# A two-layer kernel on one core: the passage from stage 1 to stage 2

## The chip, the cores and the metric

The kernel runs on one core of one Trainium2 chip. The metric is the device time of the whole program in microseconds (us). The engines of the core are TensorE (PE, its weight loads are PEld), VectorE (DVE), ScalarE (ACT), GpSimd (POOL) and SyncE (SP), which here only issues DMAs. Engines run on their own and meet at semaphores.

## The reference

The input x is 4 images of 128x128 pixels and 128 channels. Two layers are added to it, each on a group-normalised input:

```python
# layer 0
gate_A = sigmoid(conv(gate_A_kernel, xn));  gate_B = sigmoid(conv(gate_B_kernel, xn))   # 7x7, circular, per channel
a = A_kernel_on_grid * gate_A               # not zero only in the 7x7 corner of each image
b = conv(B_kernel, xn) * gate_B
# 8 steps of h = sigmoid(-a) * h + sigmoid(a) * softplus(b), from h = 0
h_final @ W_out + b_out                     # and x = x + this
# layer 1: 2-D LSTM over the 128x128 grid of gn(x), five gates; x = x + its h
```

Outside the corner a is 0, so that the eight steps give softplus(b) times a constant, `PLAIN` = 1 - 1/256. In the corner they give softplus(b) times a factor that depends on sigmoid(a): this is the corner factor.

## The kernel before

The program has three stages, each a block of its own; between two blocks all engines meet at a barrier.

**Stage 1** goes through 32 groups of 4 channels. For each group SP loads x tiles (2.3 MB, `x_in`, 4 slots) and the Toeplitz form of the convolution kernels (0.5 MB, `toep`, 3 slots). DVE and PE compute mean and variance; POOL turns the variance into a reciprocal root and normalises the tiles in place. PE convolves (L274), ACT takes the sigmoid of the gate (L310), DVE multiplies (L372, four a group), takes the absolute value (L382), ACT computes exp and ln (L315, L317), DVE adds to the softplus (L387), and SP stores 1 MB to `conv_scratch` (L199). Softplus runs one group behind: exp and ln of group g-1 lie on ACT between the second and the third sigmoid of group g. SP also stores the group's mean and reciprocal root, 8 numbers, to `stats_scratch` (L196), and loads pieces of the skewed second image into `skewed_last` (L231, the last in group 30); the end of that tile holds the LSTM weights and other side data until group 25. A few DVE operations a group (`extra`) sum the corner's convolution, `corner_conv` (128x196), and prepare LSTM weights (`largest_weights` in group 19).

Stage 1 ends when SP has waited for all stores to land. **Stage 2** multiplies by `W_out` and adds the residual. It has 64 chunks: 16 for each of 4 images. SP loads, for each chunk, 512 KB of `conv_scratch` into `h_in` and (but for the second image, whose x is in `skewed_last`) 512 KB of x into `xr_in`, with a ring of 4 slots each. In most chunks POOL corrects a few corner pixels by the factor (three small operations, L687 to L691), then PE multiplies (L660, L662) and adds the residual of a half through the identity (L664); DVE (L799) or ACT (L717) writes the half chunk to the skewed image and DVE takes its statistics (L783). ACT stores finished images to `out` while the next is computed.

Before the first chunk, stage 2 has a chain of small steps: SP loads the statistics back, broadcast over partitions (`gn`, L625), then W_out, the group mean matrix and b_out, then the first four chunks. DVE scales W_out (L754), shifts and scales `corner_conv` by the statistics (L758, L761), ACT takes a sigmoid (L701), DVE multiplies by the kernel (L767), ACT takes two sigmoids (L704, L705), DVE computes the factor (L771 to L776). POOL's first correction waits for the factor, PE's first product for POOL.

**Stage 3** is the LSTM, diagonal by diagonal: 490 steps, each with matmuls into `gates_ps`, activations to `gates`, and DVE work into `kept`, `cell` and `h_rows`. The order on each engine is the order of the code; nothing is scheduled by a planner.

## Time and profile before

| | |
|---|---|
| median of 3 runs | 2035.3 us (2034.33 to 2038.38) |
| the profiled execution: its own time | 2036.65 us |
| its span, first to last instruction | 2034.8 us |
| PE busy in the span | 1839.5 us, 90% |
| DVE busy | 1668.2 us, 82% |
| ACT busy | 1303.6 us, 64% |
| POOL busy | 295.5 us, 15% |
| mean granted TensorE clock | 0.956 of full speed |
| moved by DMA | 334.73 MB, mean 164 GB/s |

Stage 1 is about the first 514 us, stage 2 lies from 518 to 764 us, stage 3 is the rest. The busy shares are means over the three, which have different limits, so a change at one border is read from the rows around it.

### The profile page before, as it was taken

The numbers are of one execution on the slowest core, as the hardware profiler recorded it, in microseconds if no ns is written. First come the engines' busy times: TensorE is split into PE (matmuls) and PEld (weight loads), VectorE is DVE, ScalarE is ACT, GpSimd is POOL, SyncE is SP. The second block draws the span as 40 slices with busy tenths as digits, with TensorE's granted clock in tenths as the row PEclk, the third lists the DMA queues.
The fourth block names the chain that finished last, engine by engine and source line by source line (L and its number), as shares of the span: only waits on it lengthen the run. The fifth ranks groups of instructions, "written<-read, shape, count | busy, mean of one in ns | idle before, by whom it ended". The sixth has DMA issues, their size and how long they took to land.

```text
span 2034.8 us, 50237 instructions
## 1 busy us (share of the span) xinstructions
PE 1839.5 (90%) x20185; PEld 1405.1 (69%) x20185; DVE 1668.2 (82%) x4904; ACT 1303.6 (64%) x2931; POOL 295.5 (15%) x386
## 2 busy tenths in 40 slices
PE   6999999998678774899999999999999999999984
PEld 2444444443223324789999989988899899999873
DVE  4899988876687764788887899999999987888874
ACT  2777676766314424677777767666666677777763
POOL 3344343432111111000000000000000000000000
PEclk9999999999799985899999999999999999999995
DMA  7677878663889989665634333333322334335446
GB/s 303 260 284 275 314 285 307 258 250 130 286 321 385 384 307 234 115 121 96 115 74 76 79 81 84 84 81 79 73 49 59 67 76 86 68 59 106 70 84 114
DMA packets 220091, 334.73 MB, mean 164 GB/s; under 512 B 134352, under 2 KB 171600, under 8 KB 215248
## 3 DMA queue, kind: packets, MB, share of 16 engines
q1 hardware_dynamic: 196048, 239.49, 35.6%
q0 software_dynamic: 16896, 66.85, 17.9%
q10 hardware_dynamic: 6912, 25.17, 3.1%
q8 instruction: 158, 2.59, 0.5%
q14 instruction: 77, 0.63, 0.1%
...
## 4 chain that ended last, share of the span: by engine, by line
PE 27%; DVE 25%; ACT 5%; issue 3%; SPq 1%; POOL 0%; DMA 0%; DVEq 0%; ACTq 0%
PE gates_ps L1089 19%; DVE kept L1214 5%; ACT tanh_c L1191 4%; DVE cell L1232 4%; DVE h_rows L1251 3%; PE gates_ps L1114 3%; DVE h_split L1263 3%; DVE kept_sum L1219 3%; PE gates_ps L1097 3%; DVE new L1225 3%; PE gates_ps L1110 2%; DVE hsum L1278 2%; DVE h_split L1254 2%; SPq L1034 1%; DVE h_split L1242 1%
## 5 line engine op out<-in xcount | busy, mean ns | idle before, releaser
L1089 PE MATMUL gates_ps<-x_split,gate_w_split 128*128 128x26 f16 (+48 forms) x7350 | 525.0, 222 | 15.2 <-issue 12.1
L1089 PEld LDWEIGHTS gates_ps<-x_split,gate_w_split 128*128 128x128 f16 x7350 | 457.9, 98 | 21.6 <-issue 12.6
L274 PE MATMUL conv_ps<-x_in,toep 128*128 128x512 f32 x1024 | 459.7, 602 | 8.9 <-POOL x_in L253 8.3
L1089 PE MATMUL gates_ps<-h_split,gate_w_split 128*128 128x22 f16 (+44 forms) x6942 | 398.9, 208 | 44.0 <-DVE h_split L1254 23.3
L1089 PEld LDWEIGHTS gates_ps<-h_split,gate_w_split 128*128 128x128 f16 x6942 | 340.4, 98 | 61.5 <-DVE h_split L1254 25.1
L274 PEld LDWEIGHTS conv_ps<-x_in,toep 128*128 128x128 f32 x1024 | 190.2, 191 | 231.7 <-issue 219.3
L1191 ACT ACTIVATE tanh_c<-cell 128x36 f32<-128x36 f32 (+31 forms) x490 | 154.9, 316 | 286.5 <-DVE cell L1232 286.1
L1173 ACT ACTIVATE gates<-gates_ps,ps_scale 128x108 f32<-128x108 f32 (+31 forms) x490 | 287.1, 586 | 78.3 <-PE gates_ps L1089 50.4
L1214 DVE TENSOR_TENSOR kept<-gates,cell 128x72 f32<-128x72 f32 (+31 forms) x490 | 213.5, 436 | 67.0 <-ACT gates L1173 63.1
L310 ACT ACTIVATE gate<-conv_ps 64x1024 f32<-64x1024 f32 x128 | 130.4, 1019 | 169.7 <-PE conv_ps L274 168.5
L1068 POOL DMA_DIRECT2D out<-h_rows x32 | 38.9, 1215 | 1200.6 <-DVE h_rows L1251 898.2
L1097 PE MATMUL gates_ps<-ones,gate_w_bias 65*128 65x28 bf16 (+62 forms) x2100 | 201.7, 219 | 6.2 <-DVE ones L1202 5.3
L372 DVE TENSOR_TENSOR prod<-conv_ps,gate 64x1024 f32<-64x1024 f32 x128 | 156.1, 1220 | 57.5 <-ACT gate L310 54.4
L1251 DVE TENSOR_TENSOR h_rows<-gates,tanh_c 128x36 f32<-128x36 f32 (+31 forms) x490 | 145.1, 296 | 55.5 <-ACT tanh_c L1191 45.3
L1183 ACT ACTIVATE gates<-gates_ps,ps_scale 128x36 f32<-128x36 f32 (+31 forms) x490 | 182.3, 372 | 0.0
L1180 ACT ACTIVATE cand<-gates_ps,gate_bias,ps_scale 128x82 f32<-128x82 f32 (+29 forms) x350 | 169.7, 485 | 0.0
L253 POOL TENSOR_SCALAR x_in<-x_in,shift_scale 128x1152 f32<-128x1152 f32 x128 | 166.1, 1312 | 6.8 <-POOL shift_scale L248 6.8
L1089 PE MATMUL gates_ps<-hsum,gate_w_split 128*128 128x186 f16 (+42 forms) x1449 | 153.8, 250 | 7.2 <-DVE hsum L1278 1.9
L1232 DVE TENSOR_TENSOR cell<-kept_sum,new 128x36 f32<-128x36 f32 (+31 forms) x490 | 146.2, 298 | 16.9
L1159 ACT CAST x_split<-xhat 128x36 f16<-128x36 f32 (+31 forms) x490 | 151.0, 309 | 0.0
L1097 PEld LDWEIGHTS gates_ps<-ones,gate_w_bias 65*128 65x128 bf16 x2100 | 142.2, 98 | 11.3 <-DVE ones L1202 5.4
L1198 DVE TENSOR_TENSOR x_split<-xhat,x_split 128x36 f16<-128x36 f32 (+31 forms) x490 | 142.9, 292 | 3.1 <-ACT x_split L1159 3.1
...
## 6 DMA issues: line engine op xcount, KB each, us to landing
...
conv_scratch<-soft SPq DMA_DIRECT2D x32, 1024.0 KB, 5.2
h_in<-conv_scratch SPq DMA_DIRECT2D x64, 512.0 KB, 7.2
xr_in<-x_res SPq DMA_DIRECT2D x48, 512.0 KB, 8.9
toep<-toeplitz SPq DMA_DIRECT2D x32, 512.0 KB, 3.6
out<-skewed ACTq DMA_DIRECT2D x32, 512.0 KB, 7.2
out<-skewed_last ACTq DMA_DIRECT2D x16, 512.0 KB, 7.3
```

The lines of the kernel that those rows point to most:

```text
L253: op = pool.tensor_scalar(xs, xs, shift_scale[s][:, 0, b:b + 1], shift_scale[s][:, 1, b:b + 1], ALU.add, ALU.mult)
L274: mm = pe.matmul(conv_ps[m % CONV_RING][:, bb * TILES:(bb + 2) * TILES], toep[g % TOEP_SLOTS][:, c, right, :], rhs, start=(right == 0), st ...
L372: dve.tensor_tensor(prod[g % 2][main, c // 2], conv_ps[m % CONV_RING][main], gate[c // 2][main], ALU.mult).then_inc(prod_done, 1)
L1089: return pe.matmul(gate_ps[g], w_split[:, w_half, part, GATES.index(g), :], rhs, start=start, stop=stop, skip_group_check=True)
L1097: pe.matmul(columns(ps[k % 2][:, PS_SLOT[g], :], k), w_bias[0:BIAS_ROWS, q * P:(q + 1) * P], columns(ones[0:BIAS_ROWS], k), start=(g != "f ...
L1173: act.activation(gates[s][:, 0:3, 0:cols], ps[s][:, 0:3, 0:cols], ACT.Sigmoid, scale=ps_scale[:, 0:1]).then_inc(act_done, 1)
L1180: act.activation(columns(cand[s], k), columns(ps[s][:, PS_SLOT["c"], :], k), ACT.Tanh, bias=bias[:, NSIG:NSIG + 1], scale=ps_scale[:, 0:1] ...
L1183: act.activation(columns(gates[s][:, 3], k), columns(ps[s][:, PS_SLOT["o"], :], k), ACT.Sigmoid, scale=ps_scale[:, 0:1]).then_inc(act_done, 1)
L1191: act.activation(packed(tanh_c[s], k), cell[d % 2][:, b0:b1, 1 + i0:1 + i0 + n], ACT.Tanh).then_inc(act_done, 1)
L1214: dve.tensor_tensor(packed(kept[k % 2], k), packed(gates[k % 2][:, 0:2], k), up_left, ALU.mult).then_inc(cell_done, 1)
L1232: dve.tensor_tensor(cell[d % 2][:, b0:b1, 1 + i0:1 + i0 + n], packed(kept_sum[k % 2], k), packed(new[k % 2], k), ALU.add).then_inc(cell_do ...
L1251: dve.tensor_tensor(h_here(k), o, t, ALU.mult).then_inc(h_done, H_STEP if whole(k) else 1)
```

## The change

The scaling of W_out moves into stage 1's `largest_weights`, its load and that of b_out to stage 1's first loads. In the last group the statistics of groups 30 and 31 are stored ahead of group 30's result, all statistics are loaded back, and DVE and ACT compute the corner factor between the operations of group 31; DVE takes the absolute value before the softplus of group 30 there. `corner_conv` itself becomes the factor; its work tiles lie in x slot 1. The tiles `toep` and x slot 0 outlive stage 1: SP loads the first four residual chunks into x slot 0 in group 30, and after all stores have landed it loads the first three h chunks into the three `toep` slots, still in stage 1. Stage 3 uses the same memory for `xhat` slot 0, `gates` and `kept`.

```diff
-        x_in = [sb(f"x_in{s}", [P, GC, B, XROW]) for s in range(SLOTS)]
-        toep = [sb(f"toep{s}", [P, GC, 2, P]) for s in range(TOEP_SLOTS)]
+        x_in = [keep["x_slot"][:].rearrange("p (c b t) -> p c b t", c=GC, b=B)]
+        x_in += [sb(f"x_in{s}", [P, GC, B, XROW])[:] for s in range(1, SLOTS)]
+        toep = [t[:].rearrange("k (c r m) -> k c r m", c=GC, r=2) for t in keep["ring"]]
+        acc = keep["corner_conv"]
+        corner_side = x_in[1].rearrange("p c b t -> p (c b t)")
+        zed, cc, cc4 = (corner_side[:, q * K * K * B:(q + 1) * K * K * B] for q in range(3))
+        gn = corner_side[:, 3 * K * K * B:3 * K * K * B + 2 * B].rearrange("p (q b) -> p q b", q=2)
+        shift = corner_side[:, 3 * K * K * B + 2 * B:3 * K * K * B + 3 * B]
...
+                    sp.dma_start(gn[:, q, :], stats_out[:, q, :].unsqueeze(1).broadcast_to([G, GC, B])
+                                 ).then_inc(gn_loaded, 16)
+            def load_residual(n):
+                sp.dma_start(keep["x_slot"][:, n * CHUNK * TILES:(n + 1) * CHUNK * TILES],
+                             x_res[0, :, n * CHUNK * TILES:(n + 1) * CHUNK * TILES]).then_inc(keep["xr_loaded"][n], 16)
...
+            def load_h(n):
+                h = conv_out.rearrange("q (h ph) (b t) -> (q h) ph b t", h=2, b=B)
+                sp.dma_start(keep["ring"][n][:].rearrange("c (j t) -> c j t", j=CHUNK),
+                             h[:, n * CHUNK:(n + 1) * CHUNK, 0, :]).then_inc(keep["h_loaded"][n], 16)
+            def store(g):
...
+                if g < G - 2:
+                    store_stats(g)
                 sp.wait_ge(soft_done, g + 1)
                 sp.dma_start(conv_out[g * 2:g * 2 + 2].rearrange("q p t -> p q t"),
                              soft[g % 2][:].rearrange("p (q t) -> p q t", q=2)).then_inc(conv_stored[g % 2], 16)
...
+                if g == G - 2:
+                    store_stats(G - 2)
+                    store_stats(G - 1)
+                    load_stats()
+                    for n in range(RING):
+                        load_residual(n)
...
             sp.wait_ge(skewed_loaded, 16 * len(SKEWED_GROUPS))
-            for s in range(SLOTS):
-                sp.wait_ge(stats_stored[s], 16 * (G // SLOTS))
             for s in range(2):
                 sp.wait_ge(conv_stored[s], 16 * (G // 2))
+            for n in range(TOEP_SLOTS):
+                load_h(n)
...
                 sigmoid(g, 3)
+            act.wait_ge(corner_a, 1)
+            a = acc[:].rearrange("p i j -> p (i j)")
+            act.activation(zed, a, ACT.Sigmoid)
+            act.activation(cc, a, ACT.Sigmoid, scale=-1.0).then_inc(corner_sig, 1)
             exp_log(G - 1)
         @block.vector
...
             def weight_scale():
...
+            def corner_in():
+                dve.wait_ge(gn_loaded, 32)
+                chain(dve.tensor_scalar(shift, gn[:, 0, :], keep["tap_sum"][:, 0:1], None, ALU.mult))
+                by_b = acc[:].rearrange("p i (j b) -> p (i j) b", b=B)
+                for b in range(B):
+                    op = dve.tensor_scalar(by_b[:, :, b], by_b[:, :, b], shift[:, b:b + 1], gn[:, 1, b:b + 1],
+                                           ALU.add, ALU.mult)
+                op.then_inc(corner_gate, 1)
+            def corner_product():
+                dve.wait_ge(corner_sig, 1)
+                kern = keep["kernels"][:, 0, :].unsqueeze(2).broadcast_to([P, K * K, B])
+                flat_acc = acc[:].rearrange("p i (j b) -> p (i j) b", b=B)
+                dve.tensor_tensor(flat_acc, zed.rearrange("p (k b) -> p k b", b=B), kern, ALU.mult
+                                  ).then_inc(corner_a, 1)
+            def corner_factor():
+                dve.wait_ge(corner_sig, 2)
+                fac = acc[:].rearrange("p i j -> p (i j)")
+                chain(dve.tensor_scalar(zed, zed, 1.0 / PLAIN, None, ALU.mult))
+                chain(dve.scalar_tensor_tensor(out=fac, in0=cc, scalar=1.0, in1=zed, op0=ALU.add, op1=ALU.mult))
+                chain(dve.tensor_tensor(cc, cc, cc, ALU.mult))
+                chain(dve.tensor_tensor(cc4, cc, cc, ALU.mult))
+                chain(dve.scalar_tensor_tensor(out=fac, in0=cc, scalar=1.0, in1=fac, op0=ALU.add, op1=ALU.mult))
...
+                elif g == G - 1:
+                    corner_in()
...
+                if g == G - 1:
+                    corner_product()
                 multiply(g, 3)
+                if g == G - 1:
+                    absolute(g)
+                    softplus(g - 1)
+                    corner_factor()
+                    continue
                 if g:
                     softplus(g - 1)
                 absolute(g)
...
-            for q in range(2):
-                sp.dma_start(gn[:, q, :], stats[:, q, :].unsqueeze(1).broadcast_to([G, GC, B])
-                             ).then_inc(gn_loaded, 16)
-            sp.dma_start(w_raw[:], w_out).then_inc(small_loaded, 16)
             sp.dma_start(avg[:], group_mean).then_inc(small_loaded, 16)
-            sp.dma_start(b_col[:], b_out).then_inc(small_loaded, 16)
             for n in range(B * CHUNKS):
                 b, chunk = divmod(n, CHUNKS)
                 s = n % RING
                 if n >= RING:
                     wait_until_used(sp, n - RING, 0)
                     wait_until_used(sp, n - RING, 1)
-                sp.dma_start(h_in[s][:], conv[:, chunk * CHUNK:(chunk + 1) * CHUNK, b, :]).then_inc(h_loaded[s], 16)
-                if b == IN_PLACE:
+                if n >= TOEP_SLOTS:
+                    sp.dma_start(h_in[s][:], conv[:, chunk * CHUNK:(chunk + 1) * CHUNK, b, :]).then_inc(h_loaded[s], 16)
+                if b == IN_PLACE or n < RING:
                     continue
                 sp.dma_start(x_in[s][:], x_res[b, :, chunk * CHUNK * TILES:(chunk + 1) * CHUNK * TILES]
                              ).then_inc(x_loaded[s], 16)
...
-            pool.wait_ge(factor_ready, 1)
...
-            dve.scalar_tensor_tensor(out=fac, in0=cc4[:], scalar=1.0, in1=fac, op0=ALU.add, op1=ALU.mult
-                                     ).then_inc(factor_ready, 1)
+            dve.memset(eps_col[:], SCAN_EPS).then_inc(weights_ready, 1)
             dve.wait_ge(bias_ps, 1)
```

DVE before, from the products of group 31 over the border into stage 2 (L372 product, L387 softplus, L382 absolute value, the branch with the barrier, then the prelude of stage 2):

```order
L372 TENSOR_TENSOR prod<-conv_ps,gate 64x1024 [waits soft_done,gate_done]
L372 TENSOR_TENSOR prod<-conv_ps,gate 64x1024 [waits gate_done] x3
L387 SCALAR_TENSOR_TENSOR soft<-prod,soft 128x2048 [waits log_done]
L382 TENSOR_SCALAR soft<-prod 128x2048 [waits conv_stored1,prod_done]
L387 SCALAR_TENSOR_TENSOR soft<-prod,soft 128x2048 [waits log_done]
L106 UNCONDITIONAL_BRANCH
L741 UNCONDITIONAL_BRANCH [waits barrier_Pool_Activation_PE_DVE_SP_release]
L752 MEMSET eps_col 128x1
L754 TENSOR_SCALAR w_plain<-w_raw 128x128 [waits small_loaded]
L758 TENSOR_SCALAR shift<-gn,tap_sum 128x4 [waits gn_loaded]
L761 TENSOR_SCALAR corner_conv<-corner_conv,shift,gn 128x49 [waits prep]
L761 TENSOR_SCALAR corner_conv<-corner_conv,shift,gn 128x49 x3
```

DVE after, the same place (L428 product, L443 softplus, L438 absolute value):

```order
L428 TENSOR_TENSOR prod<-conv_ps,gate 64x1024 [waits soft_done,gate_done]
L428 TENSOR_TENSOR prod<-conv_ps,gate 64x1024 [waits gate_done]
L514 TENSOR_SCALAR x_in<-x_in,tap_sum 128x4 [waits gn_loaded]
L517 TENSOR_SCALAR corner_conv<-corner_conv,x_in 128x49 [waits prepared]
L517 TENSOR_SCALAR corner_conv<-corner_conv,x_in 128x49 x3
L428 TENSOR_TENSOR prod<-conv_ps,gate 64x1024 [waits gate_done]
L525 TENSOR_TENSOR corner_conv<-x_in,kernels 128x196 [waits corner_sig]
L428 TENSOR_TENSOR prod<-conv_ps,gate 64x1024 [waits gate_done]
L438 TENSOR_SCALAR soft<-prod 128x2048 [waits conv_stored1,prod_done]
L443 SCALAR_TENSOR_TENSOR soft<-prod,soft 128x2048 [waits log_done]
L531 TENSOR_SCALAR x_in<-x_in 128x196 [waits corner_sig]
L532 SCALAR_TENSOR_TENSOR corner_conv<-x_in 128x196 [waits prepared]
```

The five corner operations up to the gate now stand between the second and the third product (4 operations at L514 and L517, counted with x3) and between the third and the fourth; the six of the factor stand behind the softplus of group 30 and ahead of that of group 31, which follows them.

SP before, from the last piece of `skewed_last` to the first h chunk (L196 statistics, L199 results, L106 the end of stage 1 with its waits):

```order
L231 DMA skewed_last<-skewed_x 128x1575
L196 DMA stats_scratch<-shift_scale 1x8 [waits rstd_ready]
L199 DMA conv_scratch<-soft 128x2x1024 [waits soft_done]
L196 DMA stats_scratch<-shift_scale 1x8 [waits rstd_ready]
L199 DMA conv_scratch<-soft 128x2x1024 [waits soft_done]
L106 UNCONDITIONAL_BRANCH [waits stats_stored3,stats_stored2,conv_stored0,stats_stored1,conv_stored1,stats_stored0,skewed_loaded]
L621 UNCONDITIONAL_BRANCH [waits barrier_Pool_Activation_PE_DVE_SP_release]
L625 DMA gn<-stats_scratch 128x1x4 x2
L627 DMA w_raw<-w_out 128x128
L628 DMA avg<-group_mean 128x128
L629 DMA b_col<-b_out 128x1
L636 DMA h_in<-conv_scratch 128x4x256
```

SP after, from the statistics of groups 30 and 31 to h chunk 3 (L215 statistics, L224 their load, L228 residual chunks, L240 results, L233 h chunks):

```order
L215 DMA stats_scratch<-shift_scale 1x8 [waits rstd_ready] x2
L224 DMA x_in<-stats_scratch 128x1x4 [waits stats_stored3,stats_stored2,conv_done,stats_stored1,stats_stored0]
L224 DMA x_in<-stats_scratch 128x1x4
L228 DMA x_slot<-x_res 128x1024 x4
L280 DMA skewed_last<-skewed_x 128x1610
L240 DMA conv_scratch<-soft 128x2x1024 [waits soft_done] x2
L233 DMA ring<-conv_scratch 128x4x256 [waits conv_stored1,conv_stored0,skewed_loaded]
L233 DMA ring<-conv_scratch 128x4x256 x2
L115 UNCONDITIONAL_BRANCH
L697 UNCONDITIONAL_BRANCH [waits barrier_Pool_Activation_PE_DVE_SP_release]
L700 DMA avg<-group_mean 128x128
L708 DMA h_in<-conv_scratch 128x4x256
```

The load of the statistics, four residual chunks and three h chunks now stand ahead of the barrier, the last piece of `skewed_last` behind the residual chunks, and W_out and b_out are gone from here.

## Rows read from the trace of the kernel before

**Rows 1.** Busy us of each engine by stretch of the span, clock, DMA.

```profile
core 0: us, PE busy (x) PEld busy (x) DVE busy (x) ACT busy (x) POOL busy (x), PEclk, DMA share, GB/s
500.00:529.10 29.10, 0.58 (x2) 0.50 (x2) 12.21 (x20) 9.95 (x10) 0.78 (x4) 0.59 0.44 156
...
540.00:576.00 36.00, 35.14 (x79) 14.06 (x78) 36.00 (x38) 15.45 (x13) 7.53 (x33) 1.00 1.00 350
576.00:588.00 12.00, 6.37 (x13) 1.87 (x12) 11.96 (x13) 1.15 (x7) 1.63 (x8) 1.00 0.55 177
588.00:756.00 168.00, 133.59 (x271) 52.03 (x272) 126.28 (x137) 58.09 (x61) 25.68 (x113) 0.93 1.01 379
```

**Rows 2.** Timeline of DVE, 498 to 531.4: start us, us, instruction [idle before <-releaser].

```profile
501.61 2.48 DVE L372 TENSOR_TENSOR prod<-conv_ps,gate 64x1024 f32<-64x1024 f32 x2 [5.78 <-ACT gate L310]
504.12 2.29 DVE L387 SCALAR_TENSOR_TENSOR soft<-prod,soft 128x2048 f32<-128x2048 f32 x1
506.33 1.22 DVE L382 TENSOR_SCALAR soft<-prod 128x2048 int32<-128x2048 int32 x1
511.46 2.29 DVE L387 SCALAR_TENSOR_TENSOR soft<-prod,soft 128x2048 f32<-128x2048 f32 x1 [3.92 <-ACT soft L317]
...
522.75 0.23 DVE L754 TENSOR_SCALAR w_plain<-w_raw 128x128 f32<-128x128 f32 x1 [4.38 <-DMA b_col<-b_out]
522.89 0.22 DVE L758 TENSOR_SCALAR shift<-gn,tap_sum 128x4 f32<-128x4 f32 x1
523.15 1.02 DVE L761 TENSOR_SCALAR corner_conv<-corner_conv,shift,gn 128x49 f32<-128x49 f32 x4
...
525.66 0.26 DVE L771 TENSOR_SCALAR zed<-zed 128x196 f32<-128x196 f32 x1 [0.69 <-ACT cc L705]
...
527.54 0.36 DVE L776 SCALAR_TENSOR_TENSOR factor<-cc,factor 128x196 f32<-128x196 f32 x1
...
531.36 1.15 DVE L799 SCALAR_TENSOR_TENSOR skewed<-y_ps,bias,xr_in 128x512 f32<-128x512 f32 x1 [3.27 <-PE y_ps L660]
```

**Rows 3.** Timeline of ACT, 498 to 534.

```profile
500.56 2.06 ACT L310 ACTIVATE gate<-conv_ps 64x1024 f32<-64x1024 f32 x2
502.63 1.28 ACT L313 ACT_TABLE_LOAD   x1
507.58 1.91 ACT L315 ACTIVATE soft<-soft 128x2048 f32<-128x2048 f32 x1 [3.66 <-DVE soft L382]
...
524.21 0.37 ACT L701 ACTIVATE zed<-corner_conv 128x196 f32<-128x196 f32 x1 [4.68 <-DVE corner_conv L761]
```

**Rows 4.** Timeline of SP's DMA issues, 480 to 520.

```profile
492.21 0.37 SPq L199 DMA_DIRECT2D conv_scratch<-soft  x1
...
493.14 0.87 SPq L196 DMA_DIRECT2D stats_scratch<-shift_scale  x1
...
513.78 0.37 SPq L199 DMA_DIRECT2D conv_scratch<-soft  x1
518.25 1.25 SPq L625 DMA_DIRECT2D gn<-stats_scratch  x2
```

**Rows 5.** Timeline of all engines, 512 to 545, at the first chunk.

```profile
521.13 0.43 SPq L636 DMA_DIRECT2D h_in<-conv_scratch  x1
...
528.12 0.24 POOL L687 TENSOR_SCALAR h_in<-h_in 128x4 f32<-128x4 f32 x1 [9.78 <-DVE factor L776]
...
529.14 2.08 PE L660 MATMUL y_ps<-h_in,w_plain 128*128 128x512 f32 x2 [5.53 <-POOL h_in L691]
```

**Rows 6.** DMA issues at 492.2, 513.8, 518.2, 520.6, 521.1, 524.3: KB, us to landing.

```profile
conv_scratch<-soft SPq DMA_DIRECT2D x1, 1024.0 KB, 4.9
...
conv_scratch<-soft SPq DMA_DIRECT2D x1, 1024.0 KB, 4.0
...
gn<-stats_scratch SPq DMA_DIRECT2D x1, 2.0 KB, 2.5
...
b_col<-b_out SPq DMA_DIRECT2D x1, 0.5 KB, 2.1
...
h_in<-conv_scratch SPq DMA_DIRECT2D x1, 512.0 KB, 4.0
...
h_in<-conv_scratch SPq DMA_DIRECT2D x1, 512.0 KB, 9.6
```

**Rows 7.** PE's waits in stage 1, 22 to 500: total us, times, longest.

```profile
PE conv_ps L274 <- POOL x_in L253: 8.3, 22, 0.7
```

**Rows 8.** PE's waits in stage 3, 766 to 2035.

```profile
PE gates_ps L1089 <- issue: 20.4, 14, 2.8
```

113 lines of the change are left out of this document (46 added, 67 removed).

## The prediction

> **What bounds the kernel now.** I read the stretches first, then the timelines of the engines over the border, then the landings of single DMAs. The border, 500 to 529.1 us, is 29 us in which PE does almost nothing and no engine is busy for half of the time [rows 1]: a chain of waits. Behind it DVE is busy for 36.00 of 36 us (540 to 576) and still for 11.96 of 12 at 576 to 588, where the DMA share falls to 0.55; from 588 to 756 the DMA engines are the limit (share 1.01, 379 GB/s) [rows 1]. All loads and stores of stage 2 but the first four chunks are released by progress in stage 2 itself, so a stage that begins earlier is earlier as a whole. The question is how much earlier the first chunk comes.
>
> The chain at the border is: last two sigmoids (500.56), last two products (501.61), softplus of group 30 (504.12), absolute value (506.33 + 1.22 = 507.55), exp and ln on ACT, softplus of group 31 at 511.46 [rows 2, 3], store at 513.78, which lands after 4.0 us at 517.78, barrier, first issue of stage 2 at 518.25, 0.47 later [rows 4, 6]. Then the small loads; DVE stands 4.38 us for them [rows 2]; the first h chunk is issued at 521.13 and has landed at 525.13 [rows 5, 6], but POOL starts on it only when the corner factor is there, at 528.12, and PE at 529.14, 1.02 us after POOL [rows 5].
>
> **The change part by part.**
>
> *Products of group 31.* Between the sigmoids and between the products one corner operation each is new. On DVE the corner product takes 0.36 us (as L776 [rows 2]) and 0.04 between two operations; on ACT the sigmoid's 0.37 [rows 3] lies beside the third product. The fourth product, and all after it, is 0.4 later: softplus of group 30 would start at 504.52.
>
> *Order of absolute value and softplus.* The absolute value takes that place: 504.52 to 505.74. exp starts there and not at 507.58, 1.84 earlier. The two new sigmoids on ACT (0.37 each) and the table load (1.28 [rows 3]) follow the last gate and the corner product: 503.3 + 0.75 + 1.28 = 505.35, 0.4 before they would hold up exp. ln ends 1.84 earlier, at 509.6.
>
> *Corner factor.* DVE does softplus of group 30 from 505.74; 506.33 - 504.12 = 2.21 from its start to the next operation [rows 2], so 507.95. The six operations of the factor take 525.66 to 527.90 = 2.24, and 0.05 for the wait behind the last: 510.25. That is later than ln (509.6), so softplus of group 31 starts at 510.25, not at 511.46: 1.2 us gained, of which the factor gives 0.65 back. The store is issued at 512.57 and lands at 516.57.
>
> *Statistics.* DVE's shift and gate scaling take 522.89 to 524.17 = 1.28 [rows 2] and lie in an idle time of 5.78 us before 501.61 [rows 2], if the statistics are there by 500.3. Behind that wait stand the last two products on DVE, and behind the gate a sigmoid on ACT that the last product needs. SP stores group 29's 1 MB at 492.21, where it landed after 4.9 us with a piece of `skewed_last` issued right behind; a store alone lands after 4.0 [rows 4, 6]. Its follower is now two small stores (at most 0.87 each to issue [rows 4], and 2.1 to land as for b_col [rows 6]): 492.6 + 1.7 + 2.1 = 496.4 at most if they run beside it, 496.2 to 497.1 if they land with it. Then two issues in 1.25 and 2.5 from the second one's start [rows 4, 6]: 496.4 + 0.65 + 2.5 = 499.55, with DVE done at 500.85. I take no cost; the slack is 0.75 us. With 497.1 it is just used up.
>
> The Trainium skill ("DMA: Bandwidth & Descriptors", section on queues, rings and completion order) says that each DMA engine consumes the descriptors of a ring in order, and that a semaphore's increment is written only after the engine's earlier writes. By this the two small stores cannot land before group 29's share of their engines. No row shows a landing of a statistics store, so nothing here bears it out yet; it speaks against this change, and its case is the second rival.
>
> *Loads moved ahead.* W_out and b_out go to stage 1, where SP stands idle; the four residual chunks (2.1 MB, some 5.5 us at 379 GB/s [rows 1]) go behind the statistics, from about 498 to 504, and the last piece of `skewed_last` after them. All are down by about 507, before the store of group 30 (508) and long before 516.57. What hides them is SP's wait for group 31; uncovered, they would hold the end of stage 1.
>
> *First chunks.* SP issues h chunks 0, 1, 2 from 516.6; 0.43 each [rows 5] and gaps make 1.45, to 518.05. With 0.47 to the barrier stage 2 starts at 518.5, 0.3 later than before. Chunk 0 lands 4.0 after its issue [rows 6], at 520.6. Bounds: 2.1, as for the smallest load, and 9.6, as for h chunk 3 with seven transfers ahead [rows 6]. I take 4.0, since the queue is as empty as it was for that row. The other steps of stage 2's start (a memset, the bias product, the bias) have 2 us of cover until 520.6. POOL follows a landing by some 0.2: 520.85. PE follows by 1.02: 521.85, instead of 529.14: 7.3 us. Chunks 1 and 2 land some 1.4 us apart behind chunk 0 (512 KB at 379 GB/s), chunk 3 by about 525, each faster than DVE uses them (2.9 us a chunk would be its rate; before, chunk 3 landed 9.6 us after 524.4, 4.9 after PE's start, and did not hold DVE up). The first addition by DVE (531.36) moves by the same 7.3, and with it all.
>
> The skill's fit for one DMA (the same page, section on the anatomy of a DMA, stated for GpSimd's path) is 2.0 us and the bytes at 436 GB/s: an estimate of 3.2 us for 512 KB. The row has 4.0; by the fit the sum would be 0.8 us better.
>
> *Elsewhere.* Scaling W_out adds 0.23 us to DVE [rows 2] in group 19. PE waits for POOL, and POOL for DVE, at the start of most groups (22 waits, 8.3 us [rows 7]), so the cost is between 0 and 0.23; I take 0.2. The moved tiles of stage 3 and the shorter pieces of `skewed_last` cost nothing: the same instructions on the same shapes.
>
> **The sum.** 7.3 - 0.2 = 7.1 us. The profiled execution took 2036.65 us, its span 2034.8 and 1.85 around it; it becomes a span of 2027.7 and 2029.55 us. It stands 1.35 above the median of the runs, 2035.3, from which I predict 2028.2.
>
> **The rivals.**
>
> 1. *The forecast*: 2028.2, own range 2026.5 to 2030.
>
> 2. *The statistics come late.* Two small stores that wait for group 29's store (497.1) and then need another 2.1 us land at 499.2; the loads are there at 499.2 + 0.65 + 2.5 = 502.35, DVE's five operations end at 503.65 and the third product starts there, 2.05 later than 501.61. For: no row of their landing, and a slack of 0.75 only. Against: the small stores are issued 3 us before. All behind moves by up to 2.05: gain 5.05, 2030.3. The page named above bears on this case.
>
> 3. *Stage 2 is bound by its DMA stream from the start.* Then what counts is that the stream begins at 516.6 instead of 521.13 (4.5 us) and is 2.1 MB shorter (5.5 us): 10.0 - 0.2 gained, 2025.5. For: share 1.00 already at 540 to 576. Against: the DMA engines stand idle for half of 576 to 588 while DVE is full [rows 1], so the stream had caught up.
>
> 4. *The gain is taken back in stage 3.* PE stops there 14 times for 20.4 us in all, 2.8 at most, for nothing that the profile shows [rows 8], 1.46 each on the mean. What ends these stops no row shows; if it hangs on the phase of the DMAs beside them, that phase shifts here. Three to five more such stops cancel the gain (2032.6 to 2035.5), no change; from six on the kernel is slower, and with eight more it takes 2028.2 + 11.7 = 2039.9. For: their number follows from nothing in the code. Against: stage 3's instructions are the same, and the three runs before agree within 4 us.
>
> **Chances and range.** Forecast 0.71; late statistics 0.12; bound by DMA 0.05; taken back to no change 0.08, to slower 0.04. The measurement of this kernel tells 0.2%, 4.1 us, from no change: faster is below 2031.2. The forecast, the third case and nearly all of the second are faster: 0.86 with a small cut for a late first chunk, 0.85. Same is 0.11, slower 0.04. The range runs from the third case, 2025.5, over the second to part of the fourth and a first chunk some 3 us late: 2032.
>
> **What would show it.** In the profile after: no DVE work between the barrier and the bias but a memset; five corner operations between 495.8 and 501.6; the third product at 501.6 (right) or up to 2 us later (rival 2); softplus of group 31 released by DVE's own factor, at about 510.3; last store at 512.6; three h loads before the barrier; POOL's first correction released by the DMA at about 520.9; DVE's first addition at 524.1; stage 2's end and stage 3's start both 7 us earlier. I am wrong if the first chunk lands more than 1 us later than 4.0 after its issue, if DVE waits for DMAs in image 0, if stage 2 is shorter or longer from DVE's first addition on, or if PE's stops in stage 3 change in number.

## The result, and the profile after

| | before | after |
|---|---|---|
| median (lowest to highest) of the runs on one chip, us | 2035.3 (2032.42 to 2039.1) | 2022.99 (2021.51 to 2024.02) |
| profiled execution, us | 2036.65 | 2022.38 |
| its span, us | 2034.8 | 2020.6 |

The ratio is 0.9933 with a 95% interval of 0.9918 to 0.9948. By the medians the kernel is 12.3 us faster (13.6 by the ratio) where 7.1 were forecast, and outside the forecast range, whose lower end was 2025.5. In three further comparisons on other chips the same kernel had 0.9922, 0.9954 and 0.9944; the mean of the four ratios is 0.9938, 12.6 us (gains below are worked out from the ratios). The forecast was little more than half of what came.

The border is read first, since the whole forecast stood on it. Timeline of SP's DMA issues after, 490 to 518, columns as in [rows 2]:

```profile
491.45 0.38 SPq L240 DMA_DIRECT2D conv_scratch<-soft  x1
491.87 0.69 SPq L215 DMA_DIRECT2D stats_scratch<-shift_scale  x2
495.68 1.25 SPq L224 DMA_DIRECT2D x_in<-stats_scratch  x2
496.96 2.02 SPq L228 DMA_DIRECT2D x_slot<-x_res  x4
499.03 0.52 SPq L280 DMA_DIRECT2D skewed_last<-skewed_x  x1
507.06 4.85 SPq L240 DMA_DIRECT2D conv_scratch<-soft  x2
515.50 1.46 SPq L233 DMA_DIRECT2D ring<-conv_scratch  x3
```

The statistics' load is released at 495.68 (forecast 496.4) and three h chunks are issued at 515.50, ahead of the barrier (forecast 516.6). Landings of the store at 511.5, of the loads of 495.7 and of h chunk 0 (KB, us to landing), against the 4.0, 2.5 and 4.0 of [rows 6]:

```profile
conv_scratch<-soft SPq DMA_DIRECT2D x1, 1024.0 KB, 3.9
...
x_in<-stats_scratch SPq DMA_DIRECT2D x2, 2.0 KB, 2.1
...
ring<-conv_scratch SPq DMA_DIRECT2D x1, 512.0 KB, 3.6
```

Timeline of all engines after, 498 to 527, where [rows 2, 3, 5] have the same work before:

```profile
498.52 0.23 DVE L514 TENSOR_SCALAR x_in<-x_in,tap_sum 128x4 f32<-128x4 f32 x1 [3.45 <-DMA x_in<-stats_scratch]
498.78 1.02 DVE L517 TENSOR_SCALAR corner_conv<-corner_conv,x_in 128x49 f32<-128x49 f32 x4
...
499.78 1.02 ACT L359 ACTIVATE gate<-conv_ps 64x1024 f32<-64x1024 f32 x1
...
500.83 1.22 DVE L428 TENSOR_TENSOR prod<-conv_ps,gate 64x1024 f32<-64x1024 f32 x1 [1.02 <-ACT gate L359]
501.08 1.02 ACT L359 ACTIVATE gate<-conv_ps 64x1024 f32<-64x1024 f32 x1
501.97 0.34 DVE L525 TENSOR_TENSOR corner_conv<-x_in,kernels 128x196 f32<-128x196 f32 x1
...
503.61 1.23 DVE L438 TENSOR_SCALAR soft<-prod 128x2048 int32<-128x2048 int32 x1
504.75 2.28 DVE L443 SCALAR_TENSOR_TENSOR soft<-prod,soft 128x2048 f32<-128x2048 f32 x1
504.87 1.91 ACT L364 ACTIVATE soft<-soft 128x2048 f32<-128x2048 f32 x1 [0.60 <-DVE soft L438]
...
508.83 0.36 DVE L536 SCALAR_TENSOR_TENSOR corner_conv<-x_in,corner_conv 128x196 f32<-128x196 f32 x1
509.23 2.29 DVE L443 SCALAR_TENSOR_TENSOR soft<-prod,soft 128x2048 f32<-128x2048 f32 x1
...
519.26 0.24 POOL L759 TENSOR_SCALAR ring<-ring 128x4 f32<-128x4 f32 x1 [1.79 <-DMA ring<-conv_scratch]
...
520.27 2.08 PE L732 MATMUL y_ps<-ring,w_plain 128*128 128x512 f32 x2 [2.14 <-POOL ring L763]
...
522.49 1.14 DVE L831 SCALAR_TENSOR_TENSOR skewed<-y_ps,bias,x_slot 128x512 f32<-128x512 f32 x1 [4.17 <-PE y_ps L732]
...
526.10 1.15 DVE L831 SCALAR_TENSOR_TENSOR skewed<-y_ps,bias,x_slot 128x512 f32<-128x512 f32 x1 [1.35 <-PE y_ps L732]
```

DVE's statistics work ends at 499.80 and the third product still waits for ACT's gate until 500.83: the statistics have 1.0 us to spare. Group 31's softplus (509.23) follows DVE's own factor, and POOL's first correction follows the DMA. The first product is at 520.27 and not at 529.14 [rows 5]; the first addition at 522.49 and not at 531.36 [rows 2]: 8.87 us. Of these, 0.78 were there before the border (the last group's third sigmoid at 499.78, before 500.56 [rows 3]).

The second addition gives some back: it waits 1.35 us for PE. It stood at 534.52 before, so 8.42 are left. PE's second and third pair of matmuls after, and in before:

```profile
522.14 1.91 PE L734 MATMUL y_ps<-ring,w_plain 128*128 128x512 f32 x2
523.84 1.28 PE L736 MATMUL y_ps<-x_slot,eye 128*128 128x512 f32 x2
```

```profile
531.01 1.68 PE L662 MATMUL y_ps<-h_in,w_plain 128*128 128x512 f32 x2
532.52 1.02 PE L664 MATMUL y_ps<-xr_in,eye 128*128 128x512 f32 x2
```

They take 0.49 us more: PE's granted clock goes from 1.2 to 2.4 GHz (1.02 for two) 4.1 us behind the first product here, and 3.2 us behind it in before. That is a matter of the single execution and not of the change: in before_again, the kernel before once more, it rises 5.9 us behind. Without it the border is steadier than any other number here. From the start of PE's last convolution matmul (499.31 before, 498.54 after) to its first product it takes 29.8 us before and 21.7 after; in the seven other executions with the old border it takes 29.7 to 30.4, in the five others with the new one (after, and after_off below) 21.7 to 22.0. The border gives 8.1 us.

Stretches after, counted from stage 2's steady part and from its middle (columns as in [rows 1]):

```profile
531.00:567.00 36.00, 34.98 (x80) 14.44 (x79) 36.00 (x38) 15.82 (x14) 7.41 (x34) 1.00 0.99 349
567.00:579.00 12.00, 6.89 (x14) 1.86 (x12) 11.97 (x13) 1.27 (x8) 1.58 (x7) 1.00 0.55 181
579.00:747.00 168.00, 133.96 (x272) 52.60 (x272) 126.04 (x138) 58.01 (x61) 25.74 (x114) 0.93 1.01 380
```

They read as [rows 1] do, nine us earlier: DVE full, then the DMA engines at 1.01. PE's waits in stage 3 without a named cause, against [rows 8]:

```profile
PE gates_ps L1123 <- issue: 18.7, 13, 2.9
```

One stop and 1.7 us less. The same view has one stop more for before, 0.9 us at L1097, that [rows 8] does not show; before_again has 15 stops and 19.9 us, after_again 15 and 17.6. To place the whole difference I counted PE's matmuls in both traces (both have the same 20,185) and compared the start of the same one at the ends of five stretches:

| after minus before, us | stage 1 | border | stage 2 | first 155 us of stage 3 | rest |
|---|---|---|---|---|---|
| this execution | -0.8 | -7.6 | -1.8 | -4.0 | -0.3 |
| a second one, another chip | -0.2 | -7.6 | -2.1 | -4.5 | -0.3 |

The border gave 7.6 by this count, which has the later rise of the clock in it, of 7.3 forecast. Nearly as much again, 6.9, lies elsewhere, where I had said that nothing changes.

### The profile page after: what moved, and what is told of

Read it like the earlier page. It is cut to its first block, busy times and chain, and to the rows that moved or that the text cites. A ratio compares the mean times of both kernels' runs of the same rounds, so it can differ in the third digit from the quotient of the medians.

```text
span 2020.6 us, 50237 instructions
## 1 busy us (share of the span) xinstructions
PE 1838.8 (91%) x20185; PEld 1405.9 (70%) x20185; DVE 1666.1 (82%) x4904; ACT 1300.5 (64%) x2930; POOL 294.7 (15%) x386
## 4 chain that ended last, share of the span: by engine, by line
PE 27%; DVE 26%; ACT 6%; issue 3%; POOL 0%; DMA 0%; SPq 0%; DVEq 0%; ACTq 0%
PE gates_ps L1123 19%; DVE ring L1248 5%; ACT tanh_c L1225 4%; DVE cell L1266 4%; DVE h_rows L1285 3%; PE gates_ps L1148 3%; DVE h_split L1297 3%; DVE kept_sum L1253 3%; DVE new L1259 3%; PE gates_ps L1131 3%; PE gates_ps L1144 2%; DVE h_split L1288 2%; DVE hsum L1312 2%; DVE h_split L1276 1%; ACT ring L1207 1%
## 5 line engine op out<-in xcount | busy, mean ns | idle before, releaser
L323 PE MATMUL conv_ps<-x_in,ring 128*128 128x512 f32 x768 | 343.4, 600 | 6.3 <-POOL x_in L302 6.2
L1207 ACT ACTIVATE ring<-gates_ps,ps_scale 128x108 f32<-128x108 f32 (+31 forms) x490 | 286.6, 585 | 76.4 <-PE gates_ps L1123 49.0
L1248 DVE TENSOR_TENSOR ring<-ring,cell 128x72 f32<-128x72 f32 (+31 forms) x490 | 213.3, 435 | 65.4 <-ACT ring L1207 61.8
L323 PEld LDWEIGHTS conv_ps<-x_in,ring 128*128 128x128 f32 x768 | 142.0, 190 | 172.5 <-issue 163.2
L428 DVE TENSOR_TENSOR prod<-conv_ps,gate 64x1024 f32<-64x1024 f32 x128 | 156.1, 1220 | 52.2 <-ACT gate L359 49.8
L1285 DVE TENSOR_TENSOR h_rows<-ring,tanh_c 128x36 f32<-128x36 f32 (+31 forms) x490 | 144.8, 296 | 55.7 <-ACT tanh_c L1225 46.2
L1217 ACT ACTIVATE ring<-gates_ps,ps_scale 128x36 f32<-128x36 f32 (+31 forms) x490 | 182.1, 372 | 0.0
L1123 PEld LDWEIGHTS gates_ps<-hsum,gate_w_split 128*128 128x128 f16 x1449 | 114.2, 98 | 42.4 <-DVE hsum L1312 37.2
L1253 DVE TENSOR_TENSOR kept_sum<-ring 128x36 f32<-128x36 f32 (+31 forms) x490 | 142.2, 290 | 0.7
L1259 DVE TENSOR_TENSOR new<-ring,cand 128x36 f32<-128x36 f32 (+31 forms) x490 | 142.2, 290 | 0.0
```

The lines of the kernel that those rows point to most:

```text
L323: mm = pe.matmul(conv_ps[m % CONV_RING][:, bb * TILES:(bb + 2) * TILES], toep[g % TOEP_SLOTS][:, c, right, :], rhs, start=(right == 0), st ...
L1123: return pe.matmul(gate_ps[g], w_split[:, w_half, part, GATES.index(g), :], rhs, start=start, stop=stop, skip_group_check=True)
L1207: act.activation(gates[s][:, 0:3, 0:cols], ps[s][:, 0:3, 0:cols], ACT.Sigmoid, scale=ps_scale[:, 0:1]).then_inc(act_done, 1)
L1217: act.activation(columns(gates[s][:, 3], k), columns(ps[s][:, PS_SLOT["o"], :], k), ACT.Sigmoid, scale=ps_scale[:, 0:1]).then_inc(act_done, 1)
L1248: dve.tensor_tensor(packed(kept[k % 2], k), packed(gates[k % 2][:, 0:2], k), up_left, ALU.mult).then_inc(cell_done, 1)
L1253: dve.tensor_tensor(columns(kept_sum[k % 2], k), columns(kept[k % 2][:, 0], k), columns(kept[k % 2][:, 1], k), ALU.add).then_inc(cell_done, 1)
```

## The experiments

Every ratio is to the kernel before on the same chip, with its 95% interval. There are four more chips: A has before_again, after_again, layout and late_xh; B has pad_all, pad_stage3, after_off and factor_last; C has after_third, best, pad_xhat and soft_first; D has after_four, after_off_two, layout_two and layout_off. The table at the end of this section has their profiled executions by stretch.

**The two kernels again.** No edit.

> The kernel before once more, with a second trace. Of the 14.2 us between the two spans 8.4 stand at stage 2's second product; 1.5 more are won late in image 3 and 4.3 more in stage 3, of these 4 in its first 150 us. Theory 'one execution': these 5.8 us are the luck of the two profiled executions; the second trace of before then differs from the first by 2 us or more at these two places, and the medians of before and after differ by 8 to 9. Rival 'steady': the second trace agrees with the first within 1 us at the start of stage 3 and at its 4000th matmul, and the medians differ by 12 or more.

> The changed kernel once more, with a second trace. Theory 'one execution': the 5.8 us beyond the border shrink or grow by 2 us or more in the second trace. Rival 'steady': within 1 us of the first trace of it at stage 3's start (755.2) and end; median 2021.5 to 2024.

Measured: before 2036.49 us, 0.9996 (0.9988 to 1.0005); after 2022.57 us, 0.9922 (0.9909 to 0.9935). Both second traces agree with the first within 1 us at the start of stage 3, so the surplus is neither the first chip's alone nor that of one execution. On chips C and D after (below) had less.

**layout: the kernel before with the changed kernel's tiles, and nothing moved in time.**

```
+        "w_plain": sb("w_plain", [P, P]),
+        "b_col": sb("b_col", [P, 1]),
+        "x_slot": sb("x_slot", [P, GC * B * XROW]),
+        "ring": [sb(f"ring{s}", [P, GC * 2 * P]) for s in range(TOEP_SLOTS)],
...
-        xhat = [sb(f"xhat{s}", [P, ROWS, B, HW]) for s in range(X2_SLOTS)]
+        xhat = [prepared["x_slot"][:, 0:ROWS * B * HW].rearrange("p (r b i) -> p r b i", r=ROWS, b=B)]
+        xhat += [sb(f"xhat{s}", [P, ROWS, B, HW])[:] for s in range(1, X2_SLOTS)]
```

> The kernel before with only the memory of the changed one: Toeplitz and x slot 0 outlive stage 1 and hold stage 2's h and x slots and stage 3's xhat slot 0, gates and kept; max_diag beside the weights. No load or operation is moved. Theory 'placement': where the tiles lie gives the 5 us beyond the border: 2030 to 2031. Rival 'phase': the tiles' place costs and gives nothing: 2034 to 2037, as before; the extra comes with the time by which stage 2 is shifted.

Measured: 2030.94 us, 0.9964 (0.9953 to 0.9975). 7.3 us from placing tiles alone, with a border that is not shorter (+0.6 us). The placement does two things: stage 3 shares tiles with stage 1, and `b_col`, 4 bytes in a partition, takes 32 and shifts what lies behind it. In the kernel before, nearly everything behind `skewed_last`, `xhat` among it, begins 32 bytes off a multiple of 64 in each partition (three of stage 3's tiles, `h_rows1`, `h_split1` and `cell1`, lie the other way round in every kernel here); with the new tiles `x_in1` to `x_in3`, `skewed0`, `xhat1`, `xhat2` and most of stage 3 begin on a multiple of 64.

**late_xh: the changed kernel, with the first h and residual chunks issued behind the barrier as before.**

```
-                    for n in range(RING):
-                        load_residual(n)
...
-            for n in range(TOEP_SLOTS):
-                load_h(n)
...
-                if n >= TOEP_SLOTS:
-                    sp.dma_start(h_in[s][:], conv[:, chunk * CHUNK:(chunk + 1) * CHUNK, b, :]).then_inc(h_loaded[s], 16)
-                if b == IN_PLACE or n < RING:
+                sp.dma_start(h_in[s][:], conv[:, chunk * CHUNK:(chunk + 1) * CHUNK, b, :]).then_inc(h_loaded[s], 16)
+                if b == IN_PLACE:
```

> The changed kernel with all seven early loads (x chunks 0 to 3, h chunks 0 to 2) back in stage 2; statistics, corner factor and output weights stay in stage 1. Theory 'prelude': the chain of small steps was the cost; the first h chunk is issued at 516.3 instead of 515.5 after the last store lands, and the first product comes at about 521.3 instead of 520.3: 1 to 1.5 us slower than the changed kernel, 2023.5 to 2024.5. Rival 'DMA stream': the seven loads (3.7 MB) ahead of the stage are worth their bytes, 5 us and more: 2028 or later.

Measured: 2028.31 us, 0.9946 (0.9934 to 0.9958). By its total, 5.7 us behind after_again, it came out where the rival of that expectation had it. The stretches say otherwise. Up to the end of stage 2 it loses 2.7 us to after_again (1.9 of them at the border), and 3.0 more in stage 3's first part, long behind the loads in question. Its first product comes 22.8 us behind the last convolution matmul, 0.9 later than in after_again. The first h chunk, issued at 516.02, is there for POOL 4.0 us later (3.8 in after), but the second, with a residual chunk issued between the two, only at 522.77 (520.72 in after). The loads ahead of the barrier are the minor part of the border's gain, which speaks against rival 3.

**pad_all, pad_stage3, pad_xhat: the kernel before, and 32 empty bytes in one place.** pad_all puts them at the end of the long-lived tiles, so that nearly everything behind `skewed_last` begins on a multiple of 64; pad_stage3 moves stage 3's tiles only; pad_xhat only `xhat`.

```
pad_all:     +        ctx.enter_context(nc.sbuf_tensor("pad_last", [P, 8], F32))
pad_stage3:  +        sb("pad3", [P, 8])
pad_xhat:    +        sb("pad3", [P, 8])
                      xhat = [sb(f"xhat{s}", ...) for s in range(X2_SLOTS)]
             +        sb("pad4", [P, 8])
```

> The kernel before with 32 bytes a partition left free behind skewed_last, nothing else: every tile behind it starts at a multiple of 64 bytes, where it started 32 bytes past one (x slots, h and xr slots, skewed0, all of stage 3). Theory 'start address': this is what gave the layout kernel its 0.36%: 5 to 9 us faster than before, 2028.5 to 2032.5, won as there in the first 120 us of stage 3 and a little in stage 2. Rival 'sharing': reuse of the same memory by two stages gave it; then this kernel is as before, 2036 to 2038.

> The kernel before with the 32 bytes left free ahead of stage 3's tiles alone. If stage 3's loads of xhat are what gains, this has most of the gain of pad_all: 3.5 to 6 us faster than before. If stage 2's tiles are, within 1.5 us of before.

> The kernel before with 32 bytes left free ahead of stage 3's three xhat slots and again behind them: only these three tiles start at multiples of 64, all others lie mod 64 as before. Theory 'loads': short rows written by DMA (32 to 320 bytes a partition) gain from it, and this kernel wins the 3.7 us of pad_stage3 in stage 3's first 130 us: 0.1% to 0.25% faster. Rival 'engines': the other tiles of stage 3 gave it, and this kernel is as before.

Measured: pad_all 2031.26 us, 0.9976 (0.9967 to 0.9986); pad_stage3 2033.51 us, 0.999 (0.9981 to 0.9999); pad_xhat 2033.15 us, 0.998 (0.997 to 0.999). 32 bytes that nothing reads make the kernel faster by 2.0 to 4.9 us. All three intervals lie below 1, none reaches 0.9964. Two expectations failed: pad_stage3 was to gain 3.5 us or more and has 2.0, and pad_xhat has its total, but won 1.2 us in stage 3's first part where 3.7 were expected.

**after_off: the changed kernel with all those tiles moved 32 bytes off a multiple of 64 again.** Run twice, on chips B and D.

```
+        ctx.enter_context(nc.sbuf_tensor("pad_last", [P, 8], F32))
```

> The changed kernel with 32 bytes a partition left free behind skewed_last: its x slots 1 to 3, skewed0, xhat slots 1 and 2 and stage 3's other tiles lie 32 bytes past a multiple of 64 again, as before the change. Theory 'start address': it loses what these tiles gave, 4 to 7 us: 2026.5 to 2029.5, which is the 8.4 us of the border and little else. Rival: 2022 to 2023.5, as the changed kernel.

> The changed kernel with 32 bytes a partition left free behind skewed_last, so that start addresses modulo 64 bytes are those of before. Theory 'start address': 3 to 5 us slower than the changed kernel beside it, and 7 to 9 us (0.35% to 0.45%) faster than before, which is the border alone. Rival: within 1.5 us of the changed kernel.

Measured: 2026.89 us, 0.9958 (0.9946 to 0.9971), and 2027.7 us, 0.995 (0.9938 to 0.9962). The border's gain is kept (7.9 and 7.5 us in the profiles), but of the total some is not: 12 runs have a mean of 2027.4, the 19 runs of the changed kernel 2024.8. Most of these 19 ran on other chips. Where both versions ran on one chip, the difference is 1.2 us by the ratios on D (after_four 0.9944), where 3 to 5 were expected and the rival had 1.5 at most, and 1.6 us on B (factor_last 0.995, the changed kernel but for an order worth some 0.5 us). Both profiled executions of this kernel, 2031.46 and 2031.36 us, are the longest of their six runs, so their stretches behind the border are not typical of it.

**layout_off and layout_two: the shared tiles moved off again, and layout repeated beside it.** layout_off is layout with after_off's line.

> The same with 32 bytes left free behind skewed_last: the memory is shared between the stages as in the changed kernel, but start addresses modulo 64 bytes are those of before. Theory 'start address': as before, within 0.1%. Rival 'sharing': as the layout kernel, 0.2% or more faster.

> The kernel before with the changed one's memory, again: 0.36% faster than before in its first comparison. Theory: it repeats, 0.2% to 0.45% faster.

Measured: layout_off 2035.93 us, 0.9996 (0.9987 to 1.0004); layout_two 2032.9 us, 0.9984 (0.9973 to 0.9996). With its tiles off the multiple of 64, sharing brings nothing that can be told from 1. This speaks for the start address and against the sharing, as the three pads do, but does not settle it by itself: the intervals of the two kernels, side by side, overlap. The size does not repeat well: 7.3 us by one comparison, 3.3 by the other, which is less than was expected.

**after_third and after_four: the changed kernel on chips C and D.**

> The changed kernel a third time, as the yardstick of the kernels beside it. By its two earlier traces: stage 3's first 130 us (1800th to 5000th matmul) 4 us shorter than before, last store of stage 1 at 511.5, first product of stage 2 at 520.3; 0.65% to 0.8% faster than before.

> The changed kernel, beside its own variant with displaced tiles on the same chip. Its three comparisons so far gave 0.67%, 0.78% and 0.46%; here between 0.4% and 0.8% faster than before.

Measured: 2027.51 us, 0.9954 (0.9941 to 0.9966), and 2026.62 us, 0.9944 (0.9932 to 0.9956). The first is below the 0.65% to 0.8% that were expected. The second stands beside after_off_two (0.995): the intervals overlap, so on that chip alone the placement makes no difference that can be told for the changed kernel.

**factor_last, soft_first: two orders on DVE.** factor_last does the corner factor behind group 31's softplus; soft_first does group 30's softplus ahead of group 31's absolute value.

```
factor_last:             corner_factor()   (ahead of the last softplus)
             +        corner_factor()      (behind it)
soft_first:  -                    absolute(g)
                                  softplus of group 30
             +                    absolute(g)
```

> The changed kernel with the corner factor's six DVE operations behind the last softplus instead of ahead of it. Softplus of group 31 started at 509.23 behind the factor while ln was done at 508.72; without it the last store is issued 0.5 us earlier, and the factor (2.3 us) lies beside its landing (3.9 us). Theory: 0.5 us faster than the changed kernel, seen in the trace at the store's issue and at the first product. Rival: the order doesn't matter, since the first product waits for the first h chunk anyway and that for a landing that is no earlier.

> The changed kernel with softplus of group 30 ahead of the absolute value of group 31, as in the kernel before. The prediction's term: exp of group 31 starts 2.2 us later, ln ends at 510.9 instead of 508.7, and behind the factor softplus of group 31 starts at 511.0 instead of 509.2: last store and first product 1.7 to 1.8 us later than in the changed kernel, total 1.7 us slower.

Measured: factor_last 2025.84 us, 0.995 (0.9938 to 0.9962); soft_first 2028.03 us, 0.9954 (0.9942 to 0.9967). The totals do not tell them from after. The traces do. DVE and SP in factor_last:

```profile
508.51 2.29 DVE L443 SCALAR_TENSOR_TENSOR soft<-prod,soft 128x2048 f32<-128x2048 f32 x1 [1.72 <-ACT soft L366]
...
514.79 1.46 SPq L233 DMA_DIRECT2D ring<-conv_scratch  x3
```

and in soft_first:

```profile
510.59 2.29 DVE L443 SCALAR_TENSOR_TENSOR soft<-prod,soft 128x2048 f32<-128x2048 f32 x1 [1.84 <-ACT soft L366]
...
516.86 1.46 SPq L233 DMA_DIRECT2D ring<-conv_scratch  x3
```

In both the last softplus waits for ACT again. factor_last issues the h chunks 0.7 us ahead of after, soft_first 1.4 behind it, and their stage 1 was shorter than after's by 0.2 and 0.4. So the factor ahead of the last softplus costs 0.5 us, where the forecast said 0.65, and the order of absolute value and softplus is worth 1.8 to 2.0 (by these issues, and by the border of 5.6 against 7.6; forecast 1.84).

**best: the factor last, and x slot 0, the ring, `skewed_last` and what lies behind it on a multiple of 64, but for the three tiles named above.**

```
+        "pad_slot": sb("pad_slot", [P, 8]),
...
-                    corner_factor()
...
+            corner_factor()
...
+        ctx.enter_context(nc.sbuf_tensor("pad_last", [P, 8], F32))
```

> The changed kernel with the corner factor behind the last softplus and two gaps of 32 bytes a partition, so that x slot 0, the Toeplitz ring, skewed_last and all tiles behind it start at multiples of 64 bytes. Theory 'start address': a little more than the changed kernel has, since xhat slot 0 (a third of stage 3's x loads) is still 32 bytes off there: 0.5 us from the factor and 0 to 1.5 us from the address, 0.7% to 0.9% faster than before. Rival: no more than the changed kernel.

Measured: 2026.37 us, 0.9951 (0.9939 to 0.9964), beside after_third's 0.9954. It beats the kernel before, and nothing shows that it beats the changed one; 0.7% to 0.9% were expected.

**Where they differ.** Profiled executions against that of before, us, by the same matmuls; "at 0" kernels have their `xhat1` and `xhat2` on a multiple of 64:

| kernel | `xhat1`, `xhat2` | border | stage 2 | first 155 us of stage 3 | rest |
|---|---|---|---|---|---|
| before_again | off by 32 | +1.4 | -1.4 | +0.9 | -0.7 |
| layout_off | off by 32 | +0.8 | -1.5 | -1.6 | +0.4 |
| after_off, after_off_two | off by 32 | -7.9, -7.5 | +2.7, +1.9 | -0.3, -1.1 | +0.8, +0.6 |
| layout, layout_two | at 0 | +0.6, +1.2 | -1.2, -1.1 | -3.6, -3.9 | -0.5, -0.6 |
| pad_all, pad_stage3 | at 0 | -0.1, +0.8 | -0.1, +1.7 | -4.4, -3.8 | -0.2, -0.9 |
| pad_xhat | at 0 | +1.2 | 0.0 | -1.2 | +1.6 |
| after, after_again | at 0 | -7.6, -7.6 | -1.8, -2.1 | -4.0, -4.5 | -0.3, -0.3 |
| after_third, after_four | at 0 | -7.5, -6.5 | +0.6, -3.1 | +0.9, -1.0 | +0.1, +1.5 |
| factor_last, soft_first | at 0 | -8.0, -5.6 | -2.2, +1.2 | -4.4, -4.0 | -0.3, +0.6 |
| late_xh, best | at 0 | -5.7, -7.9 | -1.3, -1.9 | -1.5, -0.8 | +0.5, +0.5 |

The column of the border has the moment of the clock's rise in it, which was early in before's own execution: the seven others with the old border stand at -0.1 to +1.4. Single executions of one kernel differ by up to 5 us in stage 3's first part and by 1 to 4 in stage 2, so one row proves nothing. Those of after_off, after_off_two, after_third and pad_xhat are each the longest of their kernel's runs on that chip. Stage 3's first part falls into two levels, though, which a view shows directly: the stretch of 155 us from the activation table load of stage 3, in before:

```profile
769.50:774.50 5.00, 1.76 (x60) 1.68 (x61) 1.43 (x11) 2.72 (x12) 2.66 (x1) 0.50 1.48 151
765.20:920.20 155.00, 118.22 (x3449) 110.17 (x3449) 107.75 (x649) 99.22 (x429) 13.24 (x7) 0.80 0.74 156
```

in pad_all:

```profile
769.19:774.19 5.00, 1.89 (x63) 1.81 (x63) 1.55 (x11) 2.72 (x12) 2.66 (x1) 0.50 1.02 259
764.89:919.89 155.00, 123.44 (x3553) 115.28 (x3554) 111.54 (x669) 102.48 (x441) 13.24 (x7) 0.82 0.69 156
```

in after:

```profile
759.53:764.53 5.00, 1.99 (x64) 1.88 (x65) 1.62 (x12) 2.71 (x12) 2.66 (x1) 0.50 1.11 298
755.23:910.23 155.00, 123.01 (x3547) 115.06 (x3548) 111.41 (x668) 102.34 (x441) 13.24 (x7) 0.80 0.70 156
```

and in after_third:

```profile
757.56:912.56 155.00, 119.95 (x3430) 112.31 (x3431) 107.32 (x646) 98.74 (x426) 13.23 (x7) 0.78 0.70 156
```

DVE does 665 to 669 instructions in that time, or 646 to 656. All 5 executions with the tiles off by 32 are at the lower level; of the 13 with `xhat1` and `xhat2` at 0, 8 are at the higher one. By chance alone the 8 would all fall on that side 3 times in 100 (1287 of 43758 ways); the split was found in the traces and not forecast. A slow start of the loads is not what makes the level: the first row has a DMA share of 1.48 at 151 GB/s in before, and before_again is like it (130 GB/s), but layout_off has 1.02 at 260 GB/s, as pad_all, and is at the lower level all the same (656).

**What the levels are.** One of PE's stops without a named cause tells them apart, and these stops are, by the records, waits for PE's own instructions. The page of the profile counts the packets of that queue; they are of 16 KB, and 158 for 20,185 matmuls is one for 128:

```profile
q8 instruction: 158, 2.59, 0.5%
```

By the DMA records, each of the 219 stops of more than 0.5 us in stage 3, in 18 traces, ends 1.2 to 1.7 us after the end of such a packet. All of them fall on places that lie 128 matmuls apart. At none of these places in stage 3, 2628 in all, does PE start earlier than 1.2 us after the end of its packet, stop or no stop. In before and in after, at the same matmul, the 3374th:

```profile
854.77 0.21 PE L1089 MATMUL gates_ps<-x_split,gate_w_split 128*128 128x54 f16 x2 [1.78 <-issue]
```

```profile
841.43 0.55 PE L1123 MATMUL gates_ps<-x_split,gate_w_split 128*128 128x54 f16 x15
```

Before has its packet from 852.39 to 853.49, after had it from 837.98 to 839.03, 2.7 us ahead of the need. In the 8 executions of the higher level this packet starts 0.2 to 0.7 us behind the matmul 128 places earlier, and PE does not stop. In the 10 of the lower level it starts 2.6 to 5.0 us behind it, and PE stops for 0.7 to 3.4 us. All stops over 0.5 us of stage 3's first part add up to 10.7 to 12.5 us in the 8 and to 13.3 to 15.5 in the 10 (after 11.3, before 14.2: 2.9 of the 4.0 us of that stretch).

Whether the packet comes in time goes with the order of two transfers. At this place a load of `xhat` in rows of 192 bytes ends and POOL's store of `h_rows` begins. In the 8 the load ended 0.56 us or more before the store's first packet. In 9 of the 10 it ended at most 0.43 us before it, or behind it; pad_xhat is the tenth, with 0.57. The load takes 4.7 to 5.3 us in the 8 and 5.3 to 6.0 in the 10. And its rows depend on where they lie: 15 ns each in 12 executions, 20 to 22 in before, before_again, after_off, after_off_two, layout_off and best, all six at the lower level (by chance alone once in 100, 495 of 43758 ways). That is a chain from the start address to PE, read from the traces; no run varied one link of it alone, and four of the 12 with the quick rows are at the lower level too.

## Why the prediction was wrong, point by point

**The border was right in kind and 0.8 us too small.** Forecast 7.3, measured 8.1 at the first product (7.6 in this execution and 6.5 to 7.6 in four by the table's count, with the clock's rise in it). Against its steps, with the 0.78 us by which the last group came earlier taken off: softplus of group 31 was forecast at 509.5 and came at 509.23; the h chunks were forecast at 515.8 and issued at 515.50; chunk 0 took 3.6 us to land and not 4.0; POOL to PE took 1.01, as forecast 1.02. So the product came 0.8 us before its forecast (520.27, against 521.07). The 0.45 us that the second addition gives back are the clock's, and luck of the two executions: they made the count of 7.6 look nearer to the forecast than the border was. h chunk 3 took 6.7 us from its issue at 517.77, to 524.5 (forecast about 525), and held nothing up.

**The step that failed** is the last sentence of the part on the change elsewhere: "The moved tiles of stage 3 and the shorter pieces of `skewed_last` cost nothing: the same instructions on the same shapes." The shapes are the same; the start addresses are not. Placing tiles alone, with no instruction moved, made the kernel before faster in each of five comparisons, by 2.0 to 7.3 us (mean of layout, layout_two, pad_all, pad_stage3 and pad_xhat: 4.3), while before_again and layout_off, with `xhat1` and `xhat2` off the multiple of 64, have 0.9996 both. That placing alone is not free is shown by these five, all on one side, though one kernel on two chips differs as much; that it acts by the start address is what the three pads say, which change nothing else; how large it is stays between 2 and 7 us. I had not bounded that step at all, not even below nothing, and the range's lower end came from a rival on the DMA stream. With the address term as the kernel before has it, some 4 us, the forecast would have been 2024. Two of the prediction's own signs of being wrong came: stage 2 was shorter (1.8 us), and PE's stops in stage 3 changed in number.

**What of it holds in the changed kernel** is supported and not settled. The displaced version has 0.9958 and 0.995, the other 0.9933, 0.9922, 0.9954 and 0.9944; the means are 9.4 and 12.6 us of gain, 3 apart. On the two chips that had both versions they are 1 to 2 us apart, within the intervals; the rest of the 3 is that the two highest gains came from chips without the displaced version. The 9.4 us are 1.3 above the border's 8.1, which neither the border nor the address explains.

**What stays open.** The same kernel gains 0.46% on one chip and 0.78% on another, with intervals that do not touch; in the profiles it is stage 3's first part and stage 2 that differ (after_third +0.9 and +0.6, after_again -4.5 and -2.1). The first result was on the high side of that spread. Stage 3's first part holds the largest of PE's stops, at the same matmuls in every trace, with lengths that change from one execution to the next: they are waits for instruction packets, and one of them tells the two levels apart. Why a packet is late in one execution of a kernel and not in the next is not shown, and the chain from the start address over the rows of the load to the packet is read from traces only.

**The rivals.** Rival 2, late statistics, fell: its condition was a wait at the third product beyond the gate, and the trace shows DVE ready 1.0 us before the gate. The two small stores took 3.5 and 3.3 us from their issues at 491.87 and 492.23, not the 2.1 of the forecast's sum: by the semaphore updates they were down at 495.35 and 495.52, right behind the last part of group 29's megabyte at 495.32. This is the completion order that the Trainium skill states ("DMA: Bandwidth & Descriptors", section on queues, rings and completion order), and the trace agrees. It cost nothing, since that store had landed after 3.9 us and the load could go at 495.68, where 496.4 was forecast. Rival 3 named the size nearly right (10.0) by the wrong mechanism: late_xh, whose stream is 2.1 MB longer again and begins 0.5 us later than after's, should by rival 3 give back about 6 of the 10 us by the end of stage 2; it gave back 2.7 against after_again, 1.9 of them at the border. Rival 4 did not come with its sign: 13 stops and 18.7 us for 14 and 20.4 (with the stop at L1097, 15 and 21.3). In kind it was the nearest of all. Its condition was that the stops hang on the DMAs beside them, and in stage 3's first part one does: a packet of PE's instructions gets in ahead of POOL's store or behind it. It priced only more of them, not fewer. (By its own 4.1 us, slower begins at 2039.4, with eight stops more and not six.)

**W_out scaled in group 19** (0.2 us forecast) is not seen: stage 1 is 0.8 us shorter in this execution and 0.2 in the second. Of the 0.8, 0.6 come from the clock: PE's matmuls 13 and 14 take 0.66 and 0.43 us where they took 0.85 and 0.81, the granted clock having risen a matmul earlier, which differs from run to run.
